# A recommendation tower whose last blocks are written out per engine, and whose head runs three quarters of a slot sooner

**Profile.** The page is one execution under the profiler, slowest core; times in us unless marked ns, Lnnn a source line. Parts: engine busy times, 40 slices in busy tenths (PEclk is TensorE's granted clock), DMA queues, the critical chain, the costliest instruction groups (busy, mean ns, idle before and its releaser), DMA issues.

```text
span 573.4 us, 18234 instructions
## 1 busy us (share of the span) xinstructions
PE 515.0 (90%) x7515; PEld 397.7 (69%) x7515; DVE 355.3 (62%) x583; ACT 304.0 (53%) x707; POOL 397.0 (69%) x420
## 2 busy tenths in 40 slices
PE   1679899999998999989979999979988998999987
PEld 0545567677776777767748777757766776777776
DVE  6766678566765666646646676746665664666530
ACT  1345746756565555545445555546555554546542
POOL 5777777777777777777777777777777777776000
PEclk9898989999998999989999999989999998999999
DMA  7521331313132231413223141413222131413120
GB/s 223 182 63 30 88 74 26 97 30 92 35 88 39 60 67 28 100 26 90 38 71 60 27 99 27 101 26 88 39 74 53 35 90 28 98 29 82 18 71 2
DMA packets 51749, 37.23 MB, mean 65 GB/s; under 512 B 32529, under 2 KB 41553, under 8 KB 51409
## 3 DMA queue, kind: packets, MB, share of 16 engines
q1 hardware_dynamic: 38066, 22.38, 14.0%
q0 software_dynamic: 13312, 13.66, 12.5%
q10 hardware_dynamic: 288, 0.01, 0.0%
HBM read 27.09 MB, written 8.92 MB: 63 GB/s over the span
## 4 chain that ended last, share of the span: by engine, by line
POOL 62%; issue 20%; PE 15%; DMA 1%; ACT 1%; DVE 1%; ACTq 0%
POOL rows L455 62%; PE head_ps L572 3%; PE u_ps L507 2%; PE head_ps L607 2%; PE y_ps L524 1%; PE z_ps L535 1%; DMA rows<-in_table,idx_all 1%; PE head_ps L546 1%; PE front_ps L483 1%; PE head_ps L547 1%; PE head_ps L550 1%; PE front_ps L475 1%; PE y_ps L521 1%; DMA base_sb<-in_base_c 0%; PE head_ps L614 0%
## 5 line engine op out<-in xcount | busy, mean ns | idle before, releaser
L455 POOL DMA_INDIRECT rows<-in_table,idx_all x416 | 396.8, 954 | 131.5 <-issue 125.9
L954 DVE TENSOR_REDUCE y_sum<-y_sq 128x32 f32<-128x1024 f32 x64 | 78.1, 1220 | 78.1 <-ACT y_sq L762 75.1
L507 PE MATMUL u_ps<-pat,rows_n 128*64 128x192 f32 (+4 forms) x1024 | 85.4, 311 | 6.8 <-DVE rows_n L947 6.5
L507 PEld LDWEIGHTS u_ps<-pat,rows_n 128*64 128x64 f32 x1024 | 72.0, 142 | 18.8 <-DVE rows_n L947 10.6
L961 DVE TENSOR_TENSOR items<-y_ps,y_inv 128x1024 f32<-128x1024 f32 x64 | 78.4, 1224 | 2.2
L745 ACT ACTIVATE row_std<-row_var,eps_sb 128x8 f32<-128x8 f32 (+1 forms) x64 | 19.2, 300 | 109.0 <-DVE row_var L937 97.1
L762 ACT ACTIVATE y_sq<-y_ps 128x1024 f32<-128x1024 f32 x64 | 65.5, 1024 | 20.7 <-PE y_ps L524 19.4
L475 PEld LDWEIGHTS front_ps<-eye_sb,rows 128*128 128x128 f32 x208 | 22.1, 143 | 75.2 <-DMA rows<-in_table,idx_all 46.0
L524 PE MATMUL y_ps<-u_sb,ws_g 64*128 64x512 f32 x256 | 66.6, 597 | 0.0
L475 PE MATMUL front_ps<-eye_sb,rows 128*128 128x128 f32 x208 | 37.6, 295 | 25.8 <-DMA rows<-in_table,idx_all 25.5
L483 PE MATMUL front_ps<-gram,rows_t 128*128 128x128 f32 x416 | 58.6, 280 | 2.0 <-ACT rows_t L739 2.0
(11 more groups left out here) (123 smaller groups left out, 674.2 us busy)
## 6 DMA issues: line engine op xcount, KB each, us to landing
spill<-pair_mem SPq DMA_DIRECT2D x16, 544.0 KB
rows<-in_table,idx_all POOLq DMA_INDIRECT x416
dense_mem<-in_dense SPq DMA_DIRECT2D x4, 512.0 KB, 4.7
dense_sb<-in_dense SPq DMA_DIRECT2D x32, 64.0 KB
head_mem<-in_wl SPq DMA_DIRECT2D x1, 1280.0 KB
w_sb<-in_w SPq DMA_DIRECT2D x1, 1280.0 KB, 6.7
packed<-spill SPq DMA_DIRECT2D x32, 30.0 KB
packed<-spill SPq DMA_DIRECT2D x16, 54.0 KB
```

Source lines behind the costliest of these rows:

```text
L455: pool.indirect_dma_start(rows[h][:, t, :], None, table, bass.IndirectOffsetOnAxis(ap=idx_all[:, at:at + 1], axis=0)).then_inc(gathered[h] ...
L507: ins = nc.tensor.matmul(u_ps[64 * x:64 * x + 64, (lo - b0) * PROJ:(hi - b0) * PROJ], rows_n[:, ch * CHUNK_TILES + t, :], pat[:, t, lo - t ...
L954: V.tensor_reduce(out=y_sum[:], in_=y_sq[:], axis=AX, op=ALU.add).then_inc(y_summed, 1)
```

**Timings so far.**

- median of 3 runs: 575.96 us (575.14 to 576.35)
- the profiled execution: 575.24 us, its span 573.4 us
- TensorE matmul busy: 515.0 us (90%)
- GpSimd busy: 397.0 us (69%)
- VectorE, ScalarE busy: 355.3 us (62%), 304.0 us (53%)
- mean granted TensorE clock: 0.976 of full speed
- chain that ended last: GpSimd 62%, issue 20%, TensorE 15%, DMA 1%, ScalarE 1%, VectorE 1%
- idle of TensorE between 60 and 543 us, by what ended it: gathered rows 19.9 us (13 times, longest 3.2), scaled rows 5.0 us, issue 4.1 us
- granted clock by stretch: 0.91 in 20 to 40 us, 0.92 in 40 to 80, 0.99 in 80 to 240, 0.97 in 240 to 400, 0.98 in 400 to 500, 1.00 from 500 on

**Computes.**

```python
def L0(dense_t, sparse_t, ...):
    x = layer_norm(dense_t @ Wd.T, gd, bd)                         # 2048 x 128
    y = layer_norm(einsum('bnd,ed->bne', sparse_t, Ws), gs, bs)    # 26 rows of a sample
    y = layer_norm(einsum('bne,pn->bep', y, Wsi), gsi, bsi)        # 32 items
    T = concatenate([x[:, None, :], swapaxes(y, 1, 2)], axis=1)    # 33 x 128
    Z = einsum('bnd,bmd->bnm', T, T)                               # pair products
    out = layer_norm(Z[:, TRIL_I, TRIL_J] @ Wl.T, gl, bl)          # 528 -> 512, 384 used
    return out[:384]
e = stack([tbl_n[ids[:, n]] for n in range(26)], axis=1)           # gathers, 64 wide
z = L0(dense, e)
h = maximum(concatenate([z, dense], axis=1) @ W_top1 + b_top1, 0)  # 512
h = maximum(h @ W_top2 + b_top2, 0)                                # 256
y = h @ W_top3                                                     # 1
```

**Modification.** The final tail is written out per engine instead of run from the dictionaries. The warming matmuls are gone. Of the last block's nine piece loads four are issued by ScalarE, between its layer-1 evictions of block 14. The last block's o is scaled, turned and copied in three chunks, and its layer 1 goes chunk by chunk into four accumulators. In all blocks o, z, layer 1, layer 2 and the output move about three quarters of a slot forward, the dense loads come ahead of the store of the pairs, and the dense projection of the preparation moves from slots 0, 3, 6 to 0, 2, 4.

```diff
@@ -306,7 +306,7 @@
-        x_slots = {0: 1, 3: 2, 6: 3}
+        x_slots = {0: 1, 2: 2, 4: 3}
         halves = [slice(3, STEPS), slice(0, 3)]
         def prepares(i):
...
@@ -319,6 +319,9 @@
         def h1_place(c):
             return head_ps[:, c % 2, (c // 2) * HALF:(c // 2 + 1) * HALF]
+
+        h1_final = [z_ps[:, 0:HALF], head_ps[:, 1, 0:HALF], u_ps[:, 0:HALF], front_ps[:, 0:HALF]]
+        turn_final = [y_ps[:, 0, 0:HALF], y_ps[:, 1, 0:HALF], y_ps[:, 0, HALF:2 * HALF]]
         def h2_place(c):
...
@@ -362,9 +352,9 @@
         def store_pairs(eng, k):
             eng.dma_start(room(k).rearrange("j p q n -> (j p) q n"), pairs[k % 2]).then_inc(spilled, 16)
-        def load_pieces(eng, k):
-
-            for p0, n, q0, nq, step0, row0 in PIECES:
+        def load_pieces(eng, k, pieces):
+
+            for p0, n, q0, nq, step0, row0 in pieces:
                 eng.dma_start(packed[row0:row0 + n, :, step0:step0 + nq, :].rearrange("p j s n -> p j (s n)"),
                               room(k)[:, p0:p0 + n, 1 + q0:1 + q0 + nq, :].rearrange("j p q n -> p j (q n)")
                               ).then_inc(repacked, 16)
...
@@ -424,16 +414,16 @@
             def repack(k):
-                sp.wait_ge(pairs_done, 4 * k + 4)
-                wait(sp, packed_low, 2 * k)
-                store_pairs(sp, k)
-                sp.wait_ge(spilled, 16 * k + 16)
-                load_pieces(sp, k)
-                load_columns(sp, k)
                 wait(sp, h1_done, 4 * k - 4)
                 for m in range(D_CH):
                     load(head_in[k % 2], by_group(dense_sb[k % 2][:, m, :]),
                          of_block(dense[:, m, k // 2 * BODY:k // 2 * BODY + BODY], k))
+                sp.wait_ge(pairs_done, 4 * k + 4)
+                store_pairs(sp, k)
+                wait(sp, packed_low, 2 * k)
+                sp.wait_ge(spilled, 16 * k + 16)
+                load_pieces(sp, k, PIECES[:-ACT_LOADS] if k == FINAL else PIECES)
+                load_columns(sp, k)
             sp.wait_ge(zeroed, 8)
             for k in range(BLOCKS):
...
@@ -551,13 +543,14 @@
                                            stop=(st == STEPS - 1))
                 if piece == 1:
                     ins.then_inc(o_done, 1)
-                    if is_final(i, o):
-                        h1_dense_final()
-
-            def keep_warm():
-
-                for n in range(WARM):
-                    nc.tensor.matmul(y_ps[:, n % 2, :], wl_h[:, 0, 0:P], wl_h[:, 0, :], start=True, stop=True)
+
+            def turn_in_parts():
+
+                for m in range(Z_CH):
+                    pe.wait_ge(o_scaled, FINAL + m + 1)
+                    if m == 2:
+                        pe.wait_ge(zn_done, FINAL + 1)
+                    nc.tensor.transpose(turn_final[m], o_sb[:, m * P:(m + 1) * P], eye_sb[:]).then_inc(z_turned, 1)
             def z_turn(i, o):
                 pe.wait_ge(o_scaled, 2 * i + (o + 1))
@@ -565,12 +558,12 @@
                     ins = nc.tensor.transpose(o_ps[:, m * P:(m + 1) * P], o_sb[:, m * P:(m + 1) * P], eye_sb[:])
                 ins.then_inc(z_turned, 1)
-            def h1_part(o, c, parts, fresh=True):
+            def h1_part(o, c, parts):
                 for n in parts:
                     m = (n + Z_CH) % (Z_CH + D_CH)
                     x = z_sb[:, m, :] if m < Z_CH else dense_sb[o % 2][:, m - Z_CH, :]
                     ins = nc.tensor.matmul(h1_place(c), w1_sb[:, m, c * P:(c + 1) * P], x,
-                                           start=(n == 0 and fresh), stop=(n == Z_CH + D_CH - 1), skip_group_check=True)
+                                           start=(n == 0), stop=(n == Z_CH + D_CH - 1))
                 return ins
             def dense_wait(i, o):
...
-            def h1_dense_final():
-
-                dense_wait(FINAL // 2, FINAL % 2)
-                for c in range(4):
-                    h1_part(FINAL % 2, c, range(D_CH), fresh=(c < 2))
+            def h1_dense_final(chunks):
+
+                pe.wait_ge(head_in[FINAL % 2], 32 * (FINAL // 2 + 1))
+                pe.wait_ge(pairs_done, UNITS * BLOCKS)
+                for c in chunks:
+                    if c == 1:
+                        pe.wait_ge(h2_relu, 2 * FINAL)
+                    for m in range(D_CH):
+                        nc.tensor.matmul(h1_final[c], w1_sb[:, Z_CH + m, c * P:(c + 1) * P],
+                                         dense_sb[FINAL % 2][:, m, :], start=(m == 0), stop=False)
+
+            def h1_rest_final():
+
+                for m in range(Z_CH):
+                    pe.wait_ge(zn_done, FINAL + m + 1)
+                    for c in range(4):
+                        ins = nc.tensor.matmul(h1_final[c], w1_sb[:, m, c * P:(c + 1) * P], z_sb[:, m, :],
+                                               start=False, stop=(m == Z_CH - 1))
+                        if m == Z_CH - 1:
+                            ins.then_inc(h1_done, 1)
             def h1_mm(i, o, c):
-                if c == 0 and not is_final(i, o):
+                if c == 0:
                     dense_wait(i, o)
                 elif c > 1:
                     pe.wait_ge(h1_relu, 8 * i + (4 * o + c - 1))
-                if not is_final(i, o):
-                    h1_part(o, c, range(D_CH))
+                h1_part(o, c, range(D_CH))
                 if c == 0:
                     pe.wait_ge(zn_done, 2 * i + (o + 1))
                 h1_part(o, c, range(D_CH, Z_CH + D_CH)).then_inc(h1_done, 1)
             def h2_mm(i, o):
-                pe.wait_ge(h1_relu, 8 * i + (4 * o + 3))
+                if is_final(i, o):
+                    pe.wait_ge(yo_copied, FINAL)
+                else:
+                    pe.wait_ge(h1_relu, 8 * i + (4 * o + 3))
                 for c in range(H2_CH):
                     for m in range(4):
-                        if c == 0 and m == 3:
-                            pe.wait_ge(h1_relu, 8 * i + 4 * (o + 1))
+                        if c == 0 and (m == 3 or is_final(i, o)):
+                            pe.wait_ge(h1_relu, 8 * i + (4 * o + m + 1))
                         ins = nc.tensor.matmul(h2_place(c), w2_sb[:, m, c * P:(c + 1) * P], h1_sb[:, m, :],
                                                start=(m == 0), stop=(m == 3))
                     ins.then_inc(h2_done, 1)
...
@@ -632,30 +642,31 @@
             def x_turn(c):
                 pe.wait_ge(x_nrm, c + 1)
+                wait(pe, xs_done, c)
                 for b in range(X_CHUNK // P):
                     ins = nc.tensor.transpose(x_back[:, b * P:(b + 1) * P], x_rows[:, b * P:(b + 1) * P], eye_sb[:])
                 ins.then_inc(x_turned, 1)
             def x_sum_mm(c):
                 pe.wait_ge(x_done, c + 1)
-                nc.tensor.matmul(x_proj[64:65, :], ones_sb[:, 0:1], x_t[:, c * X_CHUNK:(c + 1) * X_CHUNK],
+                nc.tensor.matmul(x_back[64:65, :], ones_sb[:, 0:1], x_t[:, c * X_CHUNK:(c + 1) * X_CHUNK],
                                  start=True, stop=True).then_inc(xs_pe, 1)
-            head_early = {3: [(2, yo_mm), (1, lambda i, o: o_mm(i, o, 1))], 0: [(2, z_turn)],
-                          1: [(2, lambda i, o: h1_mm(i, o, 2))], 2: [(2, h2_mm)]}
-            head_late = {2: [(1, lambda i, o: o_mm(i, o, 0))],
-                         0: [(2, lambda i, o: h1_mm(i, o, 0)), (2, lambda i, o: h1_mm(i, o, 1))],
-                         1: [(2, lambda i, o: h1_mm(i, o, 3))]}
+            head_early = {2: [(2, yo_mm), (1, lambda i, o: o_mm(i, o, 0))], 3: [(1, z_turn)],
+                          0: [(2, lambda i, o: h1_mm(i, o, 2))], 1: [(2, h2_mm)]}
+            head_late = {2: [(1, lambda i, o: o_mm(i, o, 1))],
+                         3: [(1, lambda i, o: h1_mm(i, o, 0)), (1, lambda i, o: h1_mm(i, o, 1))],
+                         0: [(2, lambda i, o: h1_mm(i, o, 3))]}
             def prepare_slot(t):
                 coef, x_coef, const = o_ps[32:64, :], o_ps[64:65, :], o_ps[96:97, :]
+                if t - 2 in x_slots:
+                    x_sum_mm(x_slots[t - 2])
                 if t in x_slots:
                     x_mm(x_slots[t])
-                elif t - 1 in x_slots:
+                if t - 1 in x_slots:
                     x_turn(x_slots[t - 1])
-                elif t - 2 in x_slots:
-                    x_sum_mm(x_slots[t - 2])
                 if t == 2:
                     pe.wait_ge(wl_centred, 1)
                     pe.wait_ge(wl_prep, 3)
...
@@ -727,7 +742,20 @@
             x_sum_mm(0)
             passes(pe, body)
-            head_rest(head_early, head_late, keep_warm)
+            i, o = divmod(FINAL, 2)
+            z_turn(i, o - 1)
+            for c in range(4):
+                h1_mm(i, o - 1, c)
+            h2_mm(i, o - 1)
+            h1_dense_final((0,))
+            o_mm(i, o, 0)
+            o_mm(i, o, 1)
+            yo_mm(i, o - 1)
+            h1_dense_final((2, 3, 1))
+            turn_in_parts()
+            h1_rest_final()
+            h2_mm(i, o)
+            yo_mm(i, o)
```

(99 more changed lines are left out.)

**Outcome.** Faster: a run takes 0.5% less time than it did.

The changed kernel takes 573.02 us (median of 14 runs, 572.08 to 574.96), the kernel before, run beside it, 575.87 us (574.9 to 577.29). The ratio is 0.995 with a 95% interval of 0.9939 to 0.9961: 2.9 us less, between 2.2 and 3.5.

What follows compares the result with a forecast made beforehand. GpSimd's gathers were taken to bound the kernel until the last rows are gathered; behind them four savings, 1.2, 1.1, 1 and 0.3 us, sum to 3.6 us, so 572.4 us, range 571.0 to 574.3 us.

Steps and rivals of the forecast that it cites:

- GpSimd sets the pace, the moved work lies in slack, nothing before 530 us changes: Until the last rows are gathered: gathers every 1.25 us set the pace, earlier head slots and preparation gain nothing before 530 us.
- 1.2 us in slots 5 to 7, as TensorE has 2 us less to do: Last pass, slots 5 to 7: block 13's moved layers bring the last unit's y sooner; 1.2 us counted, serial chain 5.6 us.
- loads on two queues, 1.1 us: Last repack: four loads on ScalarE's queue leave SyncE seven issues, so the packed tile is read 1.1 us sooner.
- no warming matmuls, 1 us: Before the last product: without the warming matmuls (2.11 us) it starts 1 us sooner behind its data.
- chunks, 0.3 us: Last block: scale, turn and put by chunks, with dense products left to fill the wait, saves 0.3 us.
- The ends of the range: 571.0 us if the last unit gains its full 2 us; 574.3 us if ScalarE's queue lands loads no sooner.
- The strongest way to the other side: Before the last product: TensorE idles, its clock halves, some 8 us of matmuls double, about 580 us; given little, slower 0.06.

**Why the prediction came out right, with one step wrong and one gain unforeseen.**

The forecast was 572.4 us, 3.6 us less, in a range of 571.0 to 574.3; measured 573.02 us, 2.9 us less. The main cause of the measured outcome is the tail behind the last store of pairs: from that store to the copy of the last outputs it took 22.03 us before and 19.80 us after, 2.23 us less, and with the new tail on the old head slots the kernel was still 0.36% faster than before. That the number came so close is in part luck: 1.2 us that was forecast did not come, and some 0.7 us came where none was forecast.

- Step "GpSimd sets the pace, the moved work lies in slack, nothing before 530 us changes". The pace is GpSimd's: gathers go out every 1.25 us in both kernels, but for a few that take longer. "Nothing changes" holds only as far as the one pair of traces goes, where TensorE's last wait for gathered rows ends at 508.05 and 508.12 us; all runs together speak for a gain of some 0.7 us ahead of that wait (below). The last transposes did not stay level either: they came 22.73 us behind that wait before and 23.35 us after, since the new slots do a little more ahead of them.
- Step "1.2 us in slots 5 to 7, as TensorE has 2 us less to do". This failed: from TensorE's last wait for gathered rows to the last unit's y it took 34.06 us before and 34.02 after, 0.04 us less. (A slot is the work on 32 samples; slot 6 is the last but one.) TensorE did have less to do in that stretch, busy for 34.03 us before and 32.84 us after, but it then stood idle for the 1.2 us: 0.32 us for ScalarE's copy of z, 0.35 us for scaled rows, 0.52 us for the items that the last y reads. In slot 6, from its y to the last unit's y, it took 6.57 us before, with TensorE the limit, and 6.29 us after, with the serial chain the limit. The slots ahead took 0.24 us longer (27.49 and 27.73 us), as the moved work went there. The prediction took the chain as 5.6 us and as given. Before, it was 5.68 us in the last slot and 5.75 us in slot 6. The new slots made it 6.14 us in slot 6, since they put VectorE's subtraction for `packed_l` (0.55 us) ahead of the reduce, where it had stood behind the items. ScalarE's copy of `u_sb` (0.60 us) stands ahead of the root besides. Slot 6 before, then after (the first line after is the wait for z, ahead of that slot):

```profile
535.54 0.50 PE L521 MATMUL y_ps<-wss_rows,ws_b 64*128 64x512 f32 x2
...
540.06 1.23 DVE L961 TENSOR_TENSOR items<-y_ps,y_inv 128x1024 f32<-128x1024 f32 x1
...
541.20 0.55 DVE L967 TENSOR_TENSOR packed_l<-packed,packed_h 128x384 fp32r<-128x384 f32 x1
```

```profile
520.74 0.94 PE L565 MATMUL head_ps<-head_mem,w_sb 128*128 128x128 f32 x6 [0.32 <-ACT head_mem L834]
...
535.85 0.50 PE L511 MATMUL y_ps<-wss_rows,ws_b 64*128 64x512 f32 x2
...
538.11 0.55 DVE L1025 TENSOR_TENSOR packed_l<-packed,packed_h 128x384 fp32r<-128x384 f32 x1
538.25 1.26 PE L497 MATMUL u_ps<-pat,rows_n 128*64 128x96 f32 x16 [0.35 <-DVE rows_n L1005]
...
540.77 1.22 DVE L1019 TENSOR_TENSOR items<-y_ps,y_inv 128x1024 f32<-128x1024 f32 x1
```

With another 1.4 us of its work taken out of slot 6 TensorE waited 2.11 us for the items, and the last y came no sooner.

- Step "loads on two queues, 1.1 us". Right: 1.18 us between the two kernels, 1.34 us when all loads went back to one queue, where the kernel took 573.74 us. The Trainium skill, "DMA: Bandwidth & Descriptors", section "Rules for kernel authors", says that spreading transfers over the issuing engines brings no bandwidth and only saves issue time. The traces agree: `packed` was read 1.47 us behind the end of the last issue with one queue and 1.52 us with two.
- Step "no warming matmuls, 1 us". Right in kind: 0.68 us between the two kernels. Put back into the changed kernel, where the operand comes earlier, they cost 1.38 us in the trace, and the kernel took 574.47 us. Two of the four parts help each other: with the warming matmuls in place the square of the last o came 12.84 us behind the store with the loads on two queues and 12.91 us with one, so an operand that lands sooner is worth next to nothing while the matmuls stand in its way.
- Step "chunks, 0.3 us". Right: 0.37 us between the kernels, 0.32 us when they were undone alone (573.49 us).
- The ends of the range are wider than the reasons given for them: 0.8 us more in the last unit would give 571.6 us, and no gain from the second queue 573.5.
- The strongest way to the other side, a clock that falls to half without the warming matmuls, did not come. The table by stretch of the changed kernel (window; length, busy us and count of TensorE, its weight loads, VectorE, ScalarE, GpSimd; granted clock, DMA share, GB/s) shows 1.00 and 0.99, that is the 2.4 GHz level:

```profile
550.00:560.00 10.00, 9.58 (x69) 8.68 (x69) 0.97 (x2) 2.90 (x8) 0.00 (x0) 1.00 0.29 89
560.00:571.00 11.00, 8.61 (x67) 7.00 (x65) 1.03 (x4) 4.00 (x14) 0.00 (x0) 0.99 0.00 1
```

With the loads on one queue TensorE even stood idle for 2.03 us right ahead of the last o product, and the clock of the following 12 us was 1.00.

The parts sum as 0.0 + 1.18 + 0.68 + 0.37 = 2.23 us, all that the two traces show from the last wait for rows on. The timed difference is 2.9 us, 2.2 to 3.5 by its interval. The rest, some 0.7 us, lies ahead of that wait, as far as all runs together tell. Take from each kernel's timed median what its trace shows from that wait to the copy of the last outputs (63.30 us before, 61.03 us in the changed kernel). With the old head slots there remain 512.3 to 512.6 us for the kernel before and 512.5 us for the changed kernel with only those slots put back; for the five timed kernels with the new slots there remain 511.4 to 512.0 us. Over all timed runs (73 and 53) the means differ by 0.66 us, 0.34 to 0.98 with 95%. This is an estimate, since each kernel's stretch is taken from a single trace. The slots put back alone bring the old value back, with the new preparation and the earlier dense loads still in, so it goes with the head's slots.

The gathers fit this. GpSimd stands idle for 0.3 us between them in every trace and never longer, so only their own length sets when rows come. The 416 gathers took 396.8 and 396.7 us in the two traces with the old slots and 395.4 to 396.3 us in the six with the new; the total is the first number behind the bar, here for the kernel before and the changed one:

```profile
L455 POOL DMA_INDIRECT rows<-in_table,idx_all x416 | 396.8, 954 | 131.5 <-issue 125.9
L445 POOL DMA_INDIRECT rows<-in_table,idx_all x416 | 396.2, 952 | 131.7 <-issue 125.6
```

The new slots move VectorE's subtractions against the gathers, and a gather can be held up by one (last section). That this is the whole cause was not shown by a run of its own.

**What to carry to other kernels.**

When work is moved off one engine to bring a step forward, lay out the whole slot of the other engines first, with what stands between the links of the chain; the length that the chain has today is no given, as the move itself can put an instruction between its links. When many small loads end a stage, count their issues: here the end of the last issue set the landing, and four of eleven loads on a second queue took 1.2 to 1.3 us off. And compare executions leg by leg from a common event, here the last wait for gathered rows; the legs told 0.3 us where the whole time scattered by 2. Then take the legs from the timed medians: what remains is the part ahead of that event, and there a gain showed that no single pair of traces did.

**What the runs showed of the hardware that was not expected.**

A gather on GpSimd takes 0.94 to 0.95 us, but one that starts early in a VectorE subtraction with both inputs in on-chip memory is stretched. The timelines of GpSimd and of all engines in the changed kernel at the weights' remainder `wl_l`:

```profile
89.23 0.94 POOL L445 DMA_INDIRECT rows<-in_table,idx_all  x1 [0.30 <-issue]
90.48 2.46 POOL L445 DMA_INDIRECT rows<-in_table,idx_all  x1 [0.31 <-issue]
```

```profile
90.38 1.75 DVE L1099 TENSOR_TENSOR wl_l<-head_mem,wl_h 128x1536 fp32r<-128x1536 f32 x1
```

The gather lasts 1.51 us longer, and 1.65 us of the subtraction were left when it began. In the kernel before the same subtraction ran from 85.85 to 87.60 us, the gather from 86.76 us: 0.84 us left, 0.71 us longer. The same was seen with `packed_l` (`packed` less `packed_h`, 0.42 to 0.55 us long), by up to 0.36 us: of 105 gathers in the eight traces that began within it, 16 were stretched by more than 0.1 us, all of them in its first quarter of a microsecond. Of over 400 gathers that began within `items<-y_ps,y_inv` and over 200 that began within `rows_n<-rows,u_ps`, whose first or second input is an accumulator, none was stretched by more than 0.1 us, but for two that had also begun within the `packed_l` behind it.

The Trainium skill, "SBUF — State Buffer", section "Who interferes with whom", says that a VectorE instruction with two inputs from SBUF contends with a GpSimd instruction that reads SBUF, and that the order of issue decides which of them waits. The traces agree. The same section infers that such a `tensor_tensor` leaves the making of DMA descriptors on GpSimd alone; the gathers here are DMAs that GpSimd issues, and they were held up, by up to 1.51 us. All stretches together are 3.7 us of the 396.8 us that the gathers take before and 3.1 us of 396.2 us after.
